# A gated-memory stage: order of the gate sums, the maxima's hand-over and one PSUM bank

## The diff under test

The first unit's clamp (`gate_lows`) is issued before the last normalisation of unit 1, and its sums before the two `queries`. The subtraction that made `log_forget` is folded into the running sum, whose scan now adds one operand and subtracts the other. The maxima are handed from VectorE to ScalarE and back in two halves, one per unit, and the ScalarE's last table load stands between them. The mask of head 1, half 1 takes the bank of `gcol` instead of the next in turn. TensorE's unused matmuls become 5 ahead of the scores, 5 instead of 8 ahead of `gcol`, and 6 more ahead of the mask of head 1, half 1.

```diff
@@ -2295,7 +2295,10 @@
 
         def plan_head(n):
             for half in range(2):
-                fill("max", n, half)
+                if (n, half) == (1, 1):
+                    plan.fills["max", n, half] = Fill(plan["gcol"].bank)
+                else:
+                    fill("max", n, half)
                 if n >= EARLY_SCORES:
                     fill("qk", n, half)
 
@@ -2481,10 +2484,11 @@
                 if u:
                     bring_exp(u - 1)
                 forget(u)
-            bring_exp(last)
-
-            act.wait_ge(max_ready, UNITS)
-            act.copy(max_stack[0:MH, :], picked_max[:, :, :].rearrange("h s q -> h (s q)")).then_inc(max_high_ready, 1)
+            for u in two:
+                act.wait_ge(max_ready, u + 1)
+                act.copy(max_stack[0:MH, u * P:(u + 1) * P], picked_max[:, u, :]).then_inc(max_high_ready, 1)
+                if u == 0:
+                    bring_exp(last)
             f = plan["gcol"]
             act.wait_ge(f.full, f.at(0))
             act.copy(gcol[:, :, 0:MH], f.ap[:, :].rearrange("p (i w) -> p i w", i=NT)[:, :, 0:MH]).then_inc(f.read, 1)
@@ -2610,24 +2614,28 @@
                 both = [ft[u][:, :, i * P:(i + 1) * P] for i in range(PAIR)]
                 chosen(both, spare_query[:, :, :], queryT[:, :, u, :], slice(0, P)).then_inc(query_ready[u].sem, 1)
 
-            def gates(u):
+            def gate_lows(u):
 
                 f = plan[("gates", u)]
-                own = slice(u * UT, (u + 1) * UT)
                 dve.wait_ge(forget_step[u].sem, 1)
                 dve_steps.mark(dve.tensor_scalar(forget_low[u], f.ap[FROW:GROWS, 0:UT], gate_bias[FROW:GROWS, :], 0.0,
                                                  ALU.add, ALU.min))
+
+            def gate_sums(u):
+
+                f = plan[("gates", u)]
+                own = slice(u * UT, (u + 1) * UT)
                 dve.wait_ge(forget_step[u].sem, 3)
                 dve_steps.settle(dve, 0)
-                step(dve.tensor_tensor(log_forget[u], forget_low[u], forget_log[u], ALU.subtract))
-                step(dve.tensor_tensor_scan(log_sum[:, own], w["ones_row"][:, :], log_forget[u],
-                                            log_sum[:, u * UT - 1:u * UT] if u else 0.0, ALU.mult, ALU.add))
+                step(dve.tensor_tensor_scan(log_sum[:, own], forget_low[u], forget_log[u],
+                                            log_sum[:, u * UT - 1:u * UT] if u else 0.0, ALU.add, ALU.subtract))
                 dve.scalar_tensor_tensor(out=turned_in[0:MH, own], in0=f.ap[0:MH, 0:UT], scalar=gate_bias[0:MH, :],
                                          in1=log_sum[:, own], op0=ALU.add, op1=ALU.subtract).then_inc(f.read, 1)
                 dve.wait_ge(f.read, f.at(0))
 
                 step(dve.tensor_tensor_scan(run_max[:, own], w["ones_row"][:, :], turned_in[0:MH, own],
                                             run_max[:, u * UT - 1:u * UT] if u else TINY, ALU.mult, ALU.max))
+
             def pick_maxima(u):
 
                 tiles = [slice(u * UT + i * P, u * UT + (i + 1) * P) for i in range(PAIR)]
@@ -2641,6 +2649,13 @@
                 step(dve.tensor_tensor(sum_max[:, own], log_sum[:, own], run_max[:, own], ALU.add))
                 chosen([sum_max[:, t] for t in tiles], forget_exp[u][:, 0:P], picked_sum[:, u, :], slice(0, MH))\
                     .then_inc(sum_ready, 1)
+
+            def maxima_low(u):
+
+                own = slice(u * P, (u + 1) * P)
+                dve.wait_ge(max_high_ready, u + 1)
+                dve.tensor_tensor(max_stack[LOW:MSTACK, own], picked_max[:, u, :], max_stack[0:MH, own].bitcast(F32),
+                                  ALU.subtract).then_inc(max_low_ready, 1)
 
             def weigh(n):
 
@@ -2729,19 +2744,23 @@
             for k in range(1, FC):
                 next(beside, None)
                 inner_rest(k)
-            for u in (beside, fed_forward(last)):
-                for _ in u:
-                    pass
-            queries(0)
-            queries(1)
-            gates(0)
+            for _ in beside:
+                pass
+            chain = fed_forward(last)
+            for _ in range(5):
+                next(chain)
+            gate_lows(0)
+            for _ in chain:
+                pass
+            gate_sums(0)
+            for u in two:
+                queries(u)
+            gate_lows(1)
             pick_maxima(0)
-            gates(1)
+            gate_sums(1)
             pick_maxima(1)
-
-            dve.wait_ge(max_high_ready, 1)
-            dve.tensor_tensor(max_stack[LOW:MSTACK, :], picked_max[:, :, :].rearrange("h s q -> h (s q)"),
-                              max_stack[0:MH, :].bitcast(F32), ALU.subtract).then_inc(max_low_ready, 1)
+            for u in two:
+                maxima_low(u)
             for u in two:
                 pick_sums(u)
             for n in range(MH):
@@ -2918,13 +2937,14 @@
                 turn(("x4T", u), xa[u])
                 gates_of_tokens(u)
 
+            keep_clock(("qk", 0, 0), 5)
             for u in two:
                 pe.wait_ge(query_ready[u].sem, 1)
             for n in range(EARLY_SCORES):
                 for half in range(2):
                     scores(n, half)
 
-            keep_clock("gcol", 8)
+            keep_clock("gcol", 5)
             read(*(("gates", u) for u in two))
             f = opened("gcol")
             for i in range(NT):
@@ -2935,9 +2955,11 @@
             keep_clock(("max", 0, 0), 4)
             for n, half in early:
                 hide(n, half)
-            pe.wait_ge(max_low_ready, 1)
+            pe.wait_ge(max_low_ready, UNITS)
             for n in range(MH):
                 for half in range(2):
+                    if (n, half) == (1, 1):
+                        keep_clock(("max", n, half), 6)
                     if (n, half) not in early:
                         hide(n, half)
                     lower(n, half)
```

## The program it belongs to

```python
ig = x @ igate_kernel + igate_bias          # x = concat(q, k, v); 4 heads, 512 tokens
fg = x @ fgate_kernel + fgate_bias
log_fg = jax.nn.log_sigmoid(fg)
cs = jnp.cumsum(log_fg, axis=2)
log_D = where(ltr, cs - swap(cs), -inf) + swap(ig)
max_log_D = jnp.max(log_D, axis=-1, keepdims=True)
D = jnp.exp(log_D - max_log_D)
C = (q @ k.T / sqrt(DH)) * D
normalizer = jnp.maximum(jnp.abs(jnp.sum(C, -1)), jnp.exp(-max_log_D))
h = (C / (normalizer + EPS)) @ v            # then a norm per head, scale, residual, LayerNorm,
                                            # a linear layer and a last LayerNorm
```

## Where the time went without the edit

| | before |
|---|---|
| time, median of 3 (lowest to highest) | 387.74 us (385.98 to 390.47) |
| profiled execution: its time / span of its slowest core (4) | 388.09 us / 386.3 us |
| spans of cores 0 to 7 | 384.2, 383.4, 374.8, 378.0, 386.3, 375.1, 377.8, 381.4 us |
| granted TensorE clock, cores 0 to 7 | 0.853, 0.866, 0.879, 0.894, 0.850, 0.879, 0.865, 0.886 |
| busy on core 4: PE / PEld / DVE / ACT / POOL | 81% / 59% / 74% / 41% / 23% |

### Its profile

How to read it: one execution, slowest core, us unless ns; L and a number is a source line. 1 busy time by engine, 2 the same in 40 slices (tenths; PEclk the granted TensorE clock), 3 DMA queues, 4 the chain that set the end, 5 groups by cost and what they waited for, 6 DMA issues and landing times. The chain is left out here.

```text
span 386.3 us, 5095 instructions; the slowest of 8 cores (374.8 to 386.3 us)
## 1 busy us (share of the span) xinstructions
PE 314.3 (81%) x1646; PEld 228.3 (59%) x1646; DVE 285.5 (74%) x861; ACT 157.7 (41%) x310; POOL 86.9 (23%) x101
## 2 busy tenths in 40 slices
PE   0488298879998989649999999999984959778982
PEld 0246268435554534339999755999973749344631
DVE  5599970878999965965775588979988767783472
ACT  0303127825555768132224224768561312564300
POOL 8316305540000000031365525300001001420020
PEclk9959665557999999965799999999997596995798
DMA  6707529400040300015055750200000000000000
GB/s 124 232 1 98 67 41 124 111 2 0 3 110 22 90 3 0 2 31 188 2 150 147 133 140 14 96 3 1 2 2 0 0 1 2 0 0 2 0 1 27
DMA packets 24914, 18.99 MB, mean 49 GB/s; under 512 B 6616, under 2 KB 22552, under 8 KB 24888
## 3 DMA queue, kind: packets, MB, share of 16 engines
q1 hardware_dynamic: 23336, 18.25, 21.1%
q10 hardware_dynamic: 1552, 0.42, 0.8%
HBM read 15.13 MB, written 0.26 MB: 40 GB/s over the span
## 5 line engine op out<-in xcount | busy, mean ns | idle before, releaser
L932 DVE CUSTOM_DVE_ANT_0 bank<-bank,mask 128x512 f32<-128x512 f32 x64 | 43.0, 706 | 3.9 <-PE bank L1180 3.7
L1180 PE MATMUL bank<-k_stack,q_stack 128*128 128x512 f32 x64 | 31.9, 542 | 2.7 <-DVE mx L932 2.7
L955 DVE SCALAR_TENSOR_TENSOR probs<-e,cntT 128x512 f32<-128x512 f32 x40 | 27.0, 684 | 8.0 <-ACT e L735 7.9
L1199 PE MATMUL bank<-q_stack,k_stack 128*128 128x512 f32 x64 | 27.4, 446 | 4.7 <-ACT e L735 2.9
L735 ACT ACTIVATE e<-bank 128x512 f32<-128x512 f32 x40 | 23.0, 597 | 13.2 <-PE bank L1199 13.1
L2379 POOL TENSOR_TENSOR m_rstd<-m_ve,m_neg_half 128x2 f32<-128x2 f32 (+1 forms) x9 | 7.6, 841 | 78.5 <-DVE m_ve L2525 48.5
L1199 PEld LDWEIGHTS bank<-q_stack,k_stack 128*128 128x128 f32 x64 | 12.5, 196 | 19.9 <-issue 9.2
L1971 PE MATMUL bank<-wqkv_high,e_nT_high 128*128 128x384 f32 x64 | 23.9, 374 | 0.0
L1512 POOL TENSOR_TENSOR e_w_low<-room,e_w_high 128x1024 fp32r<-128x1024 f32 x8 | 19.1, 2397 | 19.1 <-ACT e_w_high L1596 18.9
L1971 PE MATMUL bank<-wqkv_low,e_nT_high 128*128 128x384 f32 x64 | 23.4, 365 | 0.0
L1971 PE MATMUL bank<-wqkv_high,e_nT_low 128*128 128x384 f32 x64 | 23.3, 363 | 0.0
(11 more groups left out here) (394 smaller groups left out, 858.1 us busy)
## 6 DMA issues: line engine op xcount, KB each, us to landing
room<-in_L_ffn_w_dram SPq DMA_DIRECT2D x8, 512.0 KB, 3.9
q_stack<-wqkv_high SPq DMA_DIRECT2D x12, 128.0 KB, 5.5
k_stack<-wqkv_high SPq DMA_DIRECT2D x8, 128.0 KB, 5.7
room<-in_L_ffn_k_proj_dram SPq DMA_DIRECT2D x2, 512.0 KB, 5.1
m_fw_raw<-in_L_ffn_o_proj_dram SPq DMA_DIRECT2D x1, 1024.0 KB, 7.4
m_fw_raw<-in_L_attn_w2T_dram SPq DMA_DIRECT2D x1, 1024.0 KB, 6.1
ft<-in_xT_dram SPq DMA_DIRECT2D x1, 512.0 KB, 9.1
x<-in_x_dram SPq DMA_DIRECT2D x1, 512.0 KB, 11.8
```

Source lines behind the costliest of these rows:

```text
L932: dve.tensor_tensor_reduce(f.ap[:, :], f.ap[:, :], mask[:, i, :], 1.0, TINY, ALU.add, ALU.max, mx[:, i, hd:hd + 1]).then_inc(f.read, 1)
L955: dve.scalar_tensor_tensor(out=probs[:, k % (2 * HG), :], in0=e[:, weighed_before(k) % AHEAD, :], scalar=1.0, in1=cntT[:, t, :], op0=ALU.m ...
L1180: pe.matmul(f.ap[:, :], q_stacks[g][:, hd % HG, i * P:(i + 1) * P], k_stacks[g // 2][:, hd % HG, :], start=True, stop=True).then_inc(f.ful ...
L1199: pe.matmul(f.ap[:, :], k_stacks[g // 2][:, n, t * P:(t + 1) * P], q_stacks[g][:, n, :], start=not logged, stop=True).then_inc(f.full, 1)
```

## Expected

A serial chain of small VectorE operations was taken to bound the kernel up to the first maximum matmul, TensorE at the slow clock behind it; 0.9 + 0.8 + 4.1 = 5.8 us at best, taken as 4.7: 383.0 us, range 378.5 to 387.3.

## Timing with the edit

The edit saved 1.4% of the run time.

| | before | after |
|---|---|---|
| time, median (lowest to highest) | 386.86 us (385.62 to 390.47) | 380.37 us (380.11 to 399.32) |
| profiled execution: time / span of its slowest core | 388.09 / 386.3 us (core 4) | 380.45 / 378.7 us (core 0) |
| spans of cores 0 to 7 after | | 378.7, 375.7, 373.4, 374.1, 372.9, 375.9, 375.9, 375.8 us |
| granted TensorE clock, cores 0 to 7 after | | 0.869, 0.887, 0.891, 0.886, 0.896, 0.869, 0.864, 0.868 |
| ratio, 95% interval | | 0.9864, 0.9816 to 0.9911 |

In the execution of 399.32 us all four cores of one die ran at a granted clock of 0.76 to 0.77; it is not in the ratio. The change makes the kernel faster by 1.4%, between 0.9% and 1.8%; by this ratio that is 5.3 us, by the two medians 6.5. The median before is 386.86 us with a fourth execution added to the three that gave 387.74.

The account below looks back on a forecast made before the run.

Parts of the forecast that it names:

- VectorE's path 1.7 us shorter: In VectorE's chain up to the first maximum matmul: folded subtraction 0.9 us, moved clamp and sums 0.9, hand-over 0.2, 0.3 back.
- First maximum matmul 0.9 us earlier: At the first maximum matmul: scores start 1.7 us after 338.52 and unused matmuls, transposes and masks follow, leaving 0.9 us.
- Sums over the keys another 0.8 us earlier: Behind the first maximum matmul: the fourth mask no longer waits in gcol's bank and picked sums end sooner, giving 0.8 us.
- 4.1 us of clock on the slowest cores: From first to last maximum matmul: with holes filled, the slowest cores gain what separates cores 0 and 5, 4.1 us.
- Beyond that core 6 loses its advantage again in the tail: In the tail: core 6, with no slow stretch between maximum matmuls (10.6 us), loses its advantage, so no gain beyond 4.1 us.
- The deduction from 5.8 to 4.7 us: On the total: core 7 gains only the first two terms and a slow stretch may still hit one of eight cores.

## Afterwards

### Why the prediction was right, and where it missed

The forecast was 383.0 us (378.5 to 387.3), a gain of 4.7 us on the 387.74 us then known; 380.37 us was measured. That is 6.5 us under the median before of 386.86 us, and 5.3 us by the ratio of 0.9864. Direction and main cause were right; one step failed and one term was counted too large, and in the sum the forecast gain was too small.

- **The main cause is TensorE's clock.** With TensorE's part of the change alone (the mask's bank, and unused matmuls in the holes of the old order) the kernel took 383.3 us; with its idle stretch in the tail filled as well, 381.9 us. With VectorE's and ScalarE's part alone it took 385.5 us, a ratio of 0.999. With everything but the added unused matmuls it took 386.9 us, a ratio of 1.000: the shorter path is worth nothing without them. Before, three cores ran at 0.50 for over 12 us in this stage and needed 49.8 us from its entry (the last transpose of the stage's input) to the end; now all eight need 42.5 to 42.7.
- **VectorE's path 1.7 us shorter:** right. It is 9.9 us instead of 11.7. The second unit's sums wait 0.20 us for their logarithm, where 0.3 was forecast, and the last subtraction of `max_stack` with its wait went from 0.88 to 0.61 us. The parts of the new order were not run one by one.
- **First maximum matmul 0.9 us earlier, because TensorE's own queue limits it:** right. It comes 10.8 us behind the start of the last normalisation instead of 11.7, and `max_stack` is ready 0.85 us before it.
- **Sums over the keys another 0.8 us earlier:** too large. They start 2.70 us behind the first maximum matmul instead of 3.58, but 0.3 of this was the slow clock, which the next term counts. On a core at full clock it was 3.28 us before, so the term is 0.6 us. Of this the bank gives 0.1 us (2.81 us with the bank as before, 2.71 with `gcol`'s, both with the new order and at full clock); the rest came with the new order, in which VectorE begins its picked sums 0.8 us ahead of the first maximum matmul, where it began them with it.
- **4.1 us of clock on the slowest cores:** too small by 1.6 us. The forecast took the difference between a long slow stretch and a short one (16.3 and 12.2 us from first to last maximum matmul). The change leaves none, and a core without one needed 10.6 us before, so the clock gave 5.7 us. The 1.6 us between 12.2 and 10.6 had been written off by the next step.
- **"Beyond that core 6 loses its advantage again in the tail" was the step that failed.** Core 6 before had no slow stretch between its maximum matmuls, but its clock fell ahead of the last eight products, which took 3.60 us. The forecast took that as the price of every core that stays at full clock. In the change it happened on none: the products took 1.99 us. The slowest core's stage so became 49.8 - 42.6 = 7.2 us shorter, not 5.8, and that of a core with a short slow stretch, like core 7, 3.1 us and not 1.7.
- **The deduction from 5.8 to 4.7 us**, for a slow stretch on one of eight cores and for cores that gain little: the first did not come, as no core in the profile fell until its TensorE was done. The second was sound. Five of eight cores gained 3.0 to 3.2 us only, and their part in the kernel's time can be why it fell by 5.3 to 6.5 us and not by 7.2. How often such a core ends last was not counted.

Part of the tail is the new order's doing. With TensorE's part alone the clock fell in the tail on seven of eight cores (last products 3.67 us on core 6); in the whole change, whose stage is 1.4 us shorter, it did not. Filling the tail's idle 1.5 us cured the former (23.2 to 23.4 us from the last maximum to the end instead of about 24.9) and changed nothing in the latter (380.5 us). So the order brings about 1.4 us of path and, in this kernel, the 1.6 us of the tail, but only once the holes are filled. That the tail escapes because it comes earlier fits these runs; it was not shown by moving the tail alone.

The Trainium skill, "TensorE: Matmul & The Clock Gate", Part 1, says that the throttled state is the default and that activity releases it. The traces agree in that the clock was 0.50 behind idle stretches and 1.00 where they were filled; but activity did not release it at once, as core 4 before was busy for 12.00 of 12.00 us at 0.50. The same page, "A second HAM failure mode: psum-queue depth-cycling", tells of another kernel in which short but frequent idles between groups of matmuls made the clock oscillate. Here one short idle more was enough: without the six unused matmuls TensorE idled 1.34 us ahead of the first products, and these took 2.78 instead of 1.49 us.

### What to carry to other kernels

Where TensorE follows a serial chain of another engine, shorten the chain and fill TensorE's holes together: reordering moves the holes, and a hole of 1.3 to 1.8 us cost 1.5 to 4.7 us through the half clock behind it here, more than the 1.4 us that the reordering saved. Unused matmuls in a stretch where TensorE only waits for another engine were free here (the first products came 2.70 us behind the first maximum matmul with the six and 2.71 without); check in the timeline that the next real matmul still starts when its operand is there. Judge the clock by all cores and by stage, down to the tail, since the slowest core sets the time and a stretch cured in one place can come back in the next.

### What the runs showed of the hardware

- Busy does not mean quickly back at full clock: before, core 4's TensorE was busy 12.00 of 12.00 us from 350 to 362 us, all at 0.50, and its eight products took 2.83 us for the first head and 2.82 for the second; core 5 fell at the same place, took 2.77 us for the first head and was back at 1.51 us for the second. What decides between the two was not isolated.
- A kernel can be faster on VectorE by 1.8 us and start its dependent matmuls 2.9 us later (13.2 against 10.3 us from the entry). The new order with the unused matmuls as before did this; with them filled in, the same order starts these matmuls 9.3 us from the entry, and what differs is the granted clock ahead of them: 0.59 in the 7 us shown above, where the change has 1.00.
- The two-operand scan (add one, subtract the other) took 0.68 us for 4x256, as long as the scan with a row of ones before, so that the absorbed subtraction of 0.41 us was free.
- The Trainium skill, "ScalarE activation tables: per-element evaluation and per-set limits", section "What a function is on this engine", gives a switch of tables at 1283 ns; the traces agree with 1.28 us for each. The last one, which now stands between the two halves of the maxima, was off the path before too: ScalarE waited 2.78 us for the picked maxima behind it.
